# A router on VectorE in thirteen places instead of seven, under a chain of cross-attention blocks

### Which function is being tuned?

```python
x1 = jnp.einsum('eth,efh->etf', x, w1)            # w1 = v1 = w2 = ctx
x2 = jnp.einsum('eth,efh->etf', x, v1)
h = jax.nn.gelu(x1, approximate=True) * x2
x = _layernorm(x + jnp.einsum('etf,efh->eth', h, w2))
...
scores = jax.nn.softmax(x @ gate_w.T, axis=-1)    # 8 experts in 4 groups
group_scores = scores.reshape(T, N_GROUP, per_group).max(-1)
_, gidx = jax.lax.top_k(group_scores, 2)          # 2 of 4 groups are kept
gmask = jnp.zeros((T, N_GROUP), scores.dtype).at[jnp.arange(T)[:, None], gidx].set(1.0)
smask = jnp.repeat(gmask, per_group, axis=1)
masked = jnp.where(smask > 0, scores, 0.0)
topk_w, topk_ids = jax.lax.top_k(masked, 2)       # 2 of 8 experts
topk_w = topk_w / topk_w.sum(-1, keepdims=True)
combine = jnp.zeros((T, N_EXPERTS), x.dtype).at[jnp.arange(T)[:, None], topk_ids].add(topk_w)
```

### What does the change do?

The first half's router is dealt over more blocks. The helpers are divided so that each operation, or two, can be called alone. The first half's softmax stays at ACC + 19; behind it the six calls at ACC + 21 to ACC + 30 become twelve calls at ACC + 21 to ACC + 43, each two blocks behind the one before. The strict comparison is now followed by `link`, as the other one was. The second half's router, in stage three, calls the same helpers in the places that it had.

```diff
+            def beats_strictly(val, n):
+                vi, vj = both_ways(val, n)
+                link(V.tensor_tensor(pairs(0, n), vi, vj, ALU.is_gt))
+
+            def beats_or_ties(val, n):
+                vi, vj = both_ways(val, n)
+                link(V.tensor_tensor(pairs(1, n), vi, vj, ALU.is_ge))
+
             def beats(val, n):
-
-                vi = val.unsqueeze(2).broadcast_to([P, HB, n, n])
-                vj = val.unsqueeze(3).broadcast_to([P, HB, n, n])
-                V.tensor_tensor(pairs(0, n), vi, vj, ALU.is_gt)
-                link(V.tensor_tensor(pairs(1, n), vi, vj, ALU.is_ge))
+                beats_strictly(val, n)
+                beats_or_ties(val, n)
...
                 if k == ACC + 19:
                     route_softmax(0)
                 if k == ACC + 21:
-                    route_groups()
+                    best_of_groups()
                 if k == ACC + 23:
-                    mask_groups()
+                    beats(groups, 4)
+                    ties(lt4[:, :, :], 4)
                 if k == ACC + 25:
-                    beats(masked, NE)
+                    rank(rank4, 4)
+                    kept_groups()
                 if k == ACC + 27:
-                    ties(lt8[:, :, :], NE)
+                    masked_scores()
                 if k == ACC + 29:
+                    beats_strictly(masked, NE)
+                if k == ACC + 31:
+                    beats_or_ties(masked, NE)
+                if k == ACC + 33:
+                    ties_by_order(lt8[:, :, :], NE)
+                if k == ACC + 35:
+                    all_beats(NE)
+                if k == ACC + 37:
                     rank(rank8, NE)
-                if k == ACC + 30:
-                    route_experts(0)
+                if k == ACC + 39:
+                    select_experts()
+                if k == ACC + 41:
+                    sum_selected()
+                if k == ACC + 43:
+                    combine_weights(0)
```

More of the change, by code:

```diff
@@ L1315, in route_shift, with both_ways, ties_by_order, all_beats @@
                 V.tensor_tensor(sh, logits[:, :, :], over_e(small[:, 0, :]), ALU.subtract).then_inc(shifted, 1)
-            def beats(val, n):
-                vi = val.unsqueeze(2).broadcast_to([P, HB, n, n])
-                vj = val.unsqueeze(3).broadcast_to([P, HB, n, n])
-                V.tensor_tensor(pairs(0, n), vi, vj, ALU.is_gt)
-                link(V.tensor_tensor(pairs(1, n), vi, vj, ALU.is_ge))
+            def both_ways(val, n):
+                return val.unsqueeze(2).broadcast_to([P, HB, n, n]), val.unsqueeze(3).broadcast_to([P, HB, n, n])
+            def beats_strictly(val, n):
[4 more added lines that the diff above has]
+                link(V.tensor_tensor(pairs(1, n), vi, vj, ALU.is_ge))
+            def beats(val, n):
+                beats_strictly(val, n)
+                beats_or_ties(val, n)
+            def ties_by_order(lt, n):
+                link(V.tensor_tensor(pairs(1, n), pairs(1, n), lt.unsqueeze(1).broadcast_to([P, HB, n, n]), ALU.mult))
+            def all_beats(n):
+                link(V.tensor_tensor(pairs(0, n), pairs(0, n), pairs(1, n), ALU.max))
             def ties(lt, n):
-                link(V.tensor_tensor(pairs(1, n), pairs(1, n), lt.unsqueeze(1).broadcast_to([P, HB, n, n]), ALU.mult))
-                link(V.tensor_tensor(pairs(0, n), pairs(0, n), pairs(1, n), ALU.max))
+                ties_by_order(lt, n)
+                all_beats(n)
             def rank(dst, n):
@@ L1340, in route_softmax, with best_of_groups, route_groups @@
                 link(V.tensor_tensor(sc, ex, over_e(small[:, 2, :]), ALU.mult))
-            def route_groups():
+            def best_of_groups():
                 link(V.tensor_tensor(groups, sc[:, :, 0::2], sc[:, :, 1::2], ALU.max))
                 ve.wait_ge(masks_made, 2)
+            def route_groups():
+                best_of_groups()
                 beats(groups, 4)
@@ L1348, in route_groups, with kept_groups, masked_scores, mask_groups @@
                 rank(rank4, 4)
-            def mask_groups():
+            def kept_groups():
                 link(V.tensor_scalar(groups, rank4, 2.0, None, ALU.is_lt))
+            def masked_scores():
                 link(V.tensor_tensor(masked.rearrange("p t (g o) -> p t g o", o=2), sc.rearrange("p t (g o) -> p t g o", o=2),
                                      groups.unsqueeze(3).broadcast_to([P, HB, 4, 2]), ALU.mult))
-            def route_experts(th):
+            def mask_groups():
+                kept_groups()
+                masked_scores()
+            def select_experts():
                 link(V.tensor_scalar(sel, rank8, 2.0, None, ALU.is_lt))
                 link(V.tensor_tensor(wt, masked, sel, ALU.mult))
+            def sum_selected():
                 link(V.tensor_reduce(small[:, 3, :], wt, axis=AX.X, op=ALU.add))
                 link(V.reciprocal(small[:, 0, :], small[:, 3, :]))
+            def combine_weights(th):
                 link(V.tensor_tensor(combine[:, HB * th:HB * (th + 1), :], wt, over_e(small[:, 0, :]), ALU.mult))
+            def route_experts(th):
+                select_experts()
+                sum_selected()
+                combine_weights(th)
             def low(k):
@@ L1420, in _ @@
                 if k == ACC + 21:
-                    route_groups()
+                    best_of_groups()
                 if k == ACC + 23:
-                    mask_groups()
+                    beats(groups, 4)
+                    ties(lt4[:, :, :], 4)
                 if k == ACC + 25:
-                    beats(masked, NE)
+                    rank(rank4, 4)
+                    kept_groups()
                 if k == ACC + 27:
-                    ties(lt8[:, :, :], NE)
+                    masked_scores()
                 if k == ACC + 29:
-                    rank(rank8, NE)
-                if k == ACC + 30:
-                    route_experts(0)
+                    beats_strictly(masked, NE)
[6 more added lines that the diff above has]
+                if k == ACC + 37:
+                    rank(rank8, NE)
+                if k == ACC + 39:
+                    select_experts()
+                if k == ACC + 41:
+                    sum_selected()
+                if k == ACC + 43:
+                    combine_weights(0)
             def hidden(u):
```

### Where does the old version spend its time?

How to read it: one execution, slowest core, us unless ns; L and a number is a source line. 1 busy time by engine, 2 the same in 40 slices (tenths; PEclk the granted TensorE clock), 3 DMA queues, 4 the chain that set the end, 5 groups by cost and what they waited for, 6 DMA issues and landing times.

```text
span 439.4 us, 7762 instructions
## 1 busy us (share of the span) xinstructions
PE 423.8 (96%) x2915; PEld 277.8 (63%) x2915; DVE 345.8 (79%) x561; ACT 307.0 (70%) x547; POOL 145.2 (33%) x165
## 2 busy tenths in 40 slices
PE   8999999999999999999999999999999999999994
PEld 5555444444444344446878887788766868988983
DVE  3898989898999999166799887689799647678655
ACT  3437989898989898898768888877967752342220
POOL 5759310000424400212468775354434421000001
PEclk9999999999999999999999999999999999999998
DMA  7300000000000000003300200000000000000000
GB/s 263 119 1 0 3 2 1 1 1 1 1 1 1 1 1 2 1 1 96 97 0 1 97 0 2 1 1 0 0 3 0 0 1 0 1 1 1 25 1 25
DMA packets 6877, 8.36 MB, mean 19 GB/s; under 512 B 1588, under 2 KB 5176, under 8 KB 6840
## 3 DMA queue, kind: packets, MB, share of 16 engines
q1 hardware_dynamic: 6280, 7.61, 5.5%
q10 hardware_dynamic: 560, 0.26, 0.2%
HBM read 7.35 MB, written 0.52 MB: 18 GB/s over the span
## 4 chain that ended last, share of the span: by engine, by line
PE 83%; DVE 11%; issue 3%; ACT 2%; POOL 0%; POOLq 0%; DVEq 0%; ACTq 0%
PE psum L934 16%; PE psum L908 13%; PE psum L1127 6%; PE psum L1026 5%; PE psum L1027 4%; PE psum L1028 4%; PE psum L1039 4%; PE psum L1040 4%; PE psum L1041 4%; DVE neg_max L1192 4%; PE psum L1112 4%; PE psum L1114 3%; PE psum L1113 3%; DVE hid L1382 2%; PE psum L875 1%
## 5 line engine op out<-in xcount | busy, mean ns | idle before, releaser
L1192 DVE TENSOR_REDUCE neg_max<-psum 128x2 f32<-128x1024 f32 x128 | 148.2, 1218 | 13.3 <-PE psum L875 13.3
L681 ACT ACTIVATE probs<-psum 128x512 f32<-128x512 f32 x224 | 118.5, 598 | 15.5 <-PE psum L908 12.4
L566 POOL TENSOR_TENSOR hid_lo<-hid,hid_hi 128x512 fp32r<-128x512 f32 (+1 forms) x51 | 66.4, 1301 | 81.6 <-ACT hid_hi L695 81.5
L1382 DVE TENSOR_TENSOR hid<-gelu,psum 128x512 f32<-128x512 f32 (+1 forms) x102 | 69.4, 684 | 27.5 <-ACT gelu L711 23.1
L934 PE MATMUL psum<-probs,v_strip 128*32 128x256 f32 x1024 | 79.9, 390 | 1.7 <-ACT o_T L667 1.7
L711 ACT ACTIVATE gelu<-psum 128x512 f32<-128x512 f32 (+1 forms) x102 | 61.1, 599 | 21.8 <-PE psum L1028 21.7
L695 ACT CAST hid_hi<-hid 128x512 fp32r<-128x512 f32 (+1 forms) x102 | 62.8, 616 | 11.9 <-DVE hid L1382 11.1
L908 PE MATMUL psum<-q_st,k_st 32*128 32x512 f32 x224 | 65.6, 495 | 0.0
L908 PEld LDWEIGHTS psum<-q_st,k_st 32*128 32x128 f32 x224 | 29.8, 181 | 44.4 <-ACT probs L681 23.8
L875 PE MATMUL psum<-k_st,q_st 32*128 32x512 f32 x232 | 57.3, 493 | 0.5 <-DVE neg_max L1192 0.5
L732 ACT ACTIVATE silu<-psum 128x512 f32<-128x512 f32 x32 | 19.0, 598 | 48.1 <-PE psum L1114 48.1
(11 more groups left out here) (165 smaller groups left out, 696.0 us busy)
## 6 DMA issues: line engine op xcount, KB each, us to landing
ctx_rows<-in_ctx SPq DMA_DIRECT2D x5, 640.0 KB, 8.9
w_rows<-in_L_ffn_w_weight SPq DMA_DIRECT2D x1, 1024.0 KB, 5.2
x_rows<-in_x SPq DMA_DIRECT2D x2, 256.0 KB, 4.1
out<-x_rows SPq DMA_DIRECT2D x1, 256.0 KB, 2.3
out<-x_rows SPq DMA_DIRECT2D x2, 128.0 KB, 1.8
wqkv<-in_L_attn_qkv_w ACTq DMA_DIRECT2D x1, 192.0 KB, 3.3
bias_v<-in_L_attn_qkv_b ACTq DMA_DIRECT2D x1, 64.0 KB, 7.1
wproj<-in_L_attn_proj_w SPq DMA_DIRECT2D x1, 64.0 KB, 10.0
```

What stands on the lines that cost most here:

```text
L566: nc.gpsimd.tensor_tensor(hid_lo[0:rows, k % 4, :], hid[0:rows, k % 3, :], hid_hi[0:rows, k % 4, :].bitcast(f32), ALU.subtract).then_inc(x ...
L681: nc.scalar.activation(probs[:, n % 2, hh, :], bank, ACT.Exp, scale=SCALE).then_inc(score_done, 1)
L1192: V.tensor_reduce(neg_max[:, u, kh, b, 2 * p:2 * (p + 1)], slot.rearrange("p (h k) -> p h k", h=2), axis=AX.X, op=ALU.max, negate=True).th ...
L1382: V.tensor_tensor(hid[0:rows, k % 3, :], gelu[0:rows, k % 2, :], cross_bank(k)[0:rows, :], ALU.mult).then_inc(xa_hid, 1)
```

### How long did it take before?

| | |
|---|---|
| time, median of 3 runs | 440.9 us (440.23 to 463.17) |
| the profiled execution: time, span | 441.23 us, 439.4 us |
| TensorE (PE) busy | 423.8 us, 96% |
| VectorE (DVE) busy | 345.8 us, 79% |
| ScalarE (ACT) busy | 307.0 us, 70% |
| GpSimd (POOL) busy | 145.2 us, 33% |
| granted TensorE clock | 0.996 of full speed |
| the chain that ended last | PE 83%, DVE 11%, issue 3%, ACT 2% |

### Did it help?

About level: a run takes 0.39% less time than it did.

The changed kernel took 439.78 us (median of 10 runs, 439.29 to 440.00), against 441.19 us for the kernel before in its 10 runs. The ratio is 0.9961, with a 95% interval of 0.9944 to 0.9978: faster by about 1.7 us, with 1.0 to 2.5 us inside the interval. The two medians lie 1.41 us apart. One run of the kernel before, of 463.17 us, lies 5% above the others and stays out of the ratio.

What follows compares the result with a forecast made beforehand. TensorE was taken to set the pace where the change acts; of 1.82 us lost beside the router's bursts, 1.5 us would come back and reach the end: 440.9 - 1.5 = 439.4 us, range 438.2 to 440.8 us.

Steps and rivals of the forecast that it cites:

- Where the change acts, and that a gain there reaches the end: Stage two, around the first half's router: TensorE sets the pace, so all of the 1.5 us regained reaches the end.
- The added waits between comparisons: Router on VectorE: the change adds two waits between comparisons that ran back to back; no time was charged for them.
- The loss to be recovered, "1.82 us": TensorE's loss beside the router's bursts: 0.41 us from 310 to 325 us, 1.41 us from 325 to 345 us; 1.5 us returns.
- Pieces of 1.20 us and 0.41 us by turns: VectorE's 8x8 comparison, dealt over pairs of blocks: long pieces overrun the idle 0.71 us by about 0.5 us, short ones return 0.3.
- An overrun of half a microsecond hardly reaches TensorE: VectorE's pairs of blocks with a long piece: products finish ahead of use, so about 0.5 us over hardly delays TensorE.
- The way to the other side, a slower kernel because each piece costs 0.26 us however short it is: Router in stage two: each of twelve pieces costs as much as a burst, 3.1 us in all, giving 442.2 us.

### Why was the prediction right, and where its steps were not?

The prediction was 439.4 us, 1.5 us less than before, with a range of 438.2 to 440.8 us. Measured were 439.78 us, 0.39% (about 1.7 us) faster.

**The main cause.** TensorE paces stage two, and it lost time where VectorE's product hid came late behind the router's dense bursts. TensorE's matmuls start 0.232 us apart when nothing holds them. Added up over the starts behind a late product, it lost 2.95 us in the kernel before and 1.21 us in the changed one, and the 1.74 us between them agrees with the measured gain. That the gain comes from room between the pieces of router, in which VectorE catches up, and not from cutting the bursts, was shown by leaving the bursts whole and setting them four blocks apart: 438.80 us (ratio 0.9943, 0.9931 to 0.9956), with 0.52 us of late starts, although GpSimd held operations of those bursts for 4.9 us in all against 3.65 us before. The twelve small pieces packed one into every block took 440.21 us and brought a wait of 1.03 us back.

**Where the change acts, and that a gain there reaches the end: right in the main.** From logits to the first expert matmul the changed kernel takes 46.69 us instead of 48.49 us, 1.80 us less. By the ratio the end came 1.7 us earlier (1.0 to 2.5 us), by the medians 1.41 us.

**The added waits between comparisons: named as two, and put at nothing.** They are four, as the second half's router in stage three calls the same comparisons. There the starts of the two 8x8 comparisons moved from 0.33 to 0.45 us apart, and those of the group comparison from 0.14 to 0.26 us. The three profiled kernels with these waits took 82.10 to 82.12 us from the first expert matmul to the end, the four without them 81.87 to 81.94 us. So about 0.2 us of the gain was lost again; no run took the waits out alone.

**The loss to be recovered, "1.82 us": mis-sized.** This was TensorE's idle time from 310 to 345 us, which the prediction laid to the router's bursts alone. Of it 0.17 us was a wait for GpSimd's remainder hid_lo ahead of the bursts, and stayed. The rest was too small. A matmul's record lasts 0.39 us or more and the next one starts after 0.232 us, so the first 0.16 us of every delay leave no gap. By starts the loss was 2.95 us. The Trainium skill, "Perfetto Trace Analysis", section "Identifying the Most-Contended Engine", warns that matmul busy time is a poor measure of how close TensorE is to its limit; this trace agrees, with a busy time of 20.00 of 20.00 us in a stretch in which TensorE lost 0.25 us in each of four pairs of blocks.

**"Pieces of 1.20 us and 0.41 us by turns": wrong.** These were the lengths foreseen for the 8x8 comparison's operations, each in a pair of blocks of its own. All four took 1.19 to 1.20 us. The length of an operation was read as its own, but it depended on where it stood: the first operation behind a product in these blocks starts while GpSimd computes its hid_lo (1.30 us) and ends just behind it. The second operation of a burst came after that and took 0.41 us; with every operation in a place of its own, nearly every one is a first one. VectorE's busy time therefore rose by 3.2 us. With each piece one block later, where hid_lo has not begun, the four took 0.41 to 0.42 us, VectorE's busy time fell to 343.7 us and the kernel took 438.51 us (ratio 0.9940, 0.9924 to 0.9955). The Trainium skill, "SBUF — State Buffer", section "Who interferes with whom", says that a VectorE instruction with two SBUF inputs contends with a GpSimd instruction that reads SBUF, and that a reduce does not; the trace agrees on both (a comparison of 0.41 us took 1.20 us, a reduce that began 0.4 us into a hid_lo took its usual 0.41 us).

**"An overrun of half a microsecond hardly reaches TensorE": wrong in the sum.** The products' lead absorbs such an overrun only while there is lead. TensorE needs 2.78 us for a pair of blocks. Where VectorE first needed more, at the group comparison, TensorE lost about 0.65 us less than the overrun: 1.17 us cost 0.52 us before, 0.83 us cost 0.20 us in the changed kernel. The overruns that came next cost their whole length: 0.23, 0.59 and 0.71 us before cost 0.22, 0.59 and 0.71 us, and in the changed kernel each of the four 8x8 operations, with 3.04 us for a pair, cost 0.25 us. That is 1.0 of the 1.21 us left.

The forecast of 1.5 us thus came close by luck, as two errors cancelled: 1.1 us too little to recover (1.82 instead of 2.95), and 0.9 us too little left behind (0.3 instead of 1.21).

**The way to the other side, a slower kernel because each piece costs 0.26 us however short it is:** the price was about right, 0.25 us, though it came from a mean of idle time and not from VectorE's 3.04 us against 2.78 us; and only the four pairs of 8x8 pieces paid it in full, and one earlier place 0.20 us.

### What carries over to other kernels?

Where one engine runs ahead of another, ask how much backlog several blocks in a row leave, not whether one burst fits into one gap: whole bursts with an empty pair of blocks behind each beat the same work cut small but set on busy places. Read the loss of a pipelined engine from the distance between its starts, not from idle time or busy share. Before moving a small VectorE operation on SBUF operands, see what GpSimd does at the new place: one block decided between 0.41 and 1.20 us.

### What did the runs show of the hardware?

- A small VectorE operation on SBUF operands that begins during GpSimd's hid_lo can last until just behind its end (0.03 to 0.29 us behind it in the changed kernel): 0.18 us became 0.96 us and 0.41 us became 1.20 us in the changed kernel, and 0.42 us became 1.56 us with the seven bursts whole and one block later. It hits operations between two tensors and also the comparison with a constant (0.18 to 0.95 us in the changed kernel), which has one tensor input; the reduces were not lengthened, nor were a reciprocal (0.18 us) or the product hid, which has one input in PSUM (0.69 us within a hid_lo in the kernel before).
- The reverse was seen too, smaller: a hid_lo of GpSimd that began 0.10 us into a VectorE comparison of 0.42 us lasted 1.47 us instead of 1.30 us (again with the seven bursts one block later).
- A wait for the result between two comparisons of VectorE moved the second one's start by 0.12 us (0.33 to 0.45 us behind the first for 8x8, 0.14 to 0.26 us for the groups, in stage three).
